# Second pass of a convolution block: the stored chunks' scaling and addition shared among ScalarE, VectorE and GpSimd

### What does this kernel compute?

```python
def _gn(v, G=32, eps=1e-5):                       # group normalisation
    g = v.reshape(B_, G, C_ // G, H_, W_)
    m = jnp.mean(g, axis=(2, 3, 4), keepdims=True)
    s = jnp.var(g, axis=(2, 3, 4), keepdims=True)
    return ((g - m) / jnp.sqrt(s + eps)).reshape(v.shape)

idx = jnp.arange(IN_C)[None, :] + S * jnp.arange(OUT_C)[:, None]
kernel = conv[:, 0, 0][idx]                       # 512 x 512, from 1023 values
out = jnp.einsum('bchw,oc->bohw', _gn(x), kernel)
mean = jnp.mean(out, axis=(0, 2, 3), keepdims=True)
var = jnp.var(out, axis=(0, 2, 3), keepdims=True)
out = (out - mean) * jax.lax.rsqrt(var + EPS) * gamma + beta
x = x + relu(out)
```

### What does the change do?

For each stored chunk, tiles 0 and 1 are scaled with ReLU by ScalarE as before, and GpSimd instead of VectorE adds x to them (`join`). Tiles 2 and 3 are scaled by VectorE with a multiply and an add (`scale_spilled`), and VectorE takes the maximum with 0 in the same instruction as the addition of x (`finish_spilled`). ScalarE does a chunk's two activations together. The tables say beside which of the ten formed chunks each piece stands.

```diff
-RELU_AT = (((0, 0), (0, 1)), ((0, 2), (0, 3)), ((1, 0), (1, 1)), ((1, 2), (1, 3)), ((2, 0), (2, 1)), ((2, 2), (2, 3)),
-           ((3, 0),), ((3, 1), (3, 2)), ((3, 3),), ())
-ADD_AT = {2: 0, 4: 1, 6: 2, 9: 3}
+RELU_AT = (0, 2, 4, 7)
+JOIN_AT = (1, 3, 5, 8)
+SCALE_AT = (0, 2, 5, 7)
+FINISH_AT = (1, 3, 6, 8)
...
+        def spills_at(table, r, start):
+
+            return [spill for spill, at in enumerate(table) if r == max(at, start)]
...
                     if l in SPILLED:
-                        sp.wait_ge(added_spill, 2 * (NSP * j + SPILLED.index(l) + 1))
+                        sp.wait_ge(joined, NSP * j + SPILLED.index(l) + 1)
+                        sp.wait_ge(added_spill, NSP * j + SPILLED.index(l) + 1)
...
-            def add_spilled(j, spill, half):
+            def scale_spilled(j, spill):
+
+                dve.wait_ge(bn_ready, 1)
+                dve.wait_ge(y_back[spill], 16 * (j + 1))
+                for ot in range(CH, CT):
+                    yt = y2_slots[spill][:, ot, :]
+                    last = v.tensor_scalar(yt, yt, bn_a[:, ot:ot + 1], bn_b[:, ot:ot + 1], ALU.mult, ALU.add)
+                last.then_inc(spill_scaled, 1)
+
+            def finish_spilled(j, spill):
 
                 l = SPILLED[spill]
-                tiles = slice(CH * half, CH * half + CH)
-                xk = xbuf[:, l // NCH, tiles, cols(l % NCH)]
-                dve.wait_ge(bn_spill_ready, CT * (NSP * j + spill) + CH * half + CH)
+                xk = xbuf[:, l // NCH, CH:, cols(l % NCH)]
+                dve.wait_ge(spill_scaled, NSP * j + spill + 1)
                 dve.wait_ge(*x_arrival(j, l))
-                v.tensor_tensor(xk, y2_slots[spill][:, tiles], xk, ALU.add).then_inc(added_spill, 1)
+                v.scalar_tensor_tensor(xk, y2_slots[spill][:, CH:], 0.0, xk, ALU.max, ALU.add).then_inc(added_spill, 1)
...
-                    if r + 1 in ADD_AT and not (first and r < 2):
-                        add_spilled(j, ADD_AT[r + 1], 0)
-                    if r in ADD_AT:
-                        if first and r == 2:
-                            add_spilled(j, ADD_AT[r], 0)
-                        add_spilled(j, ADD_AT[r], 1)
+                    for spill in spills_at(SCALE_AT, r, 2 if first else 0):
+                        scale_spilled(j, spill)
+                    for spill in spills_at(FINISH_AT, r, 2 if first else 0):
+                        finish_spilled(j, spill)
...
+            def join(j, spill):
+
+                l = SPILLED[spill]
+                xk = xbuf[:, l // NCH, 0:CH, cols(l % NCH)]
+                pool.wait_ge(bn_spill_ready, NSP * j + spill + 1)
+                pool.wait_ge(*x_arrival(j, l))
+                p.tensor_tensor(xk, y2_slots[spill][:, 0:CH], xk, ALU.add).then_inc(joined, 1)
+
+            def pair2(j, first=False):
                 for r in range(NF):
                     n = NF * j + r
                     pool.wait_ge(sum_hi2_ready, n + 1)
                     p.tensor_tensor(split[:, (NF * j + r) % SPLITS, 1, CT:], x_sum2[:, (NF * j + r) % 2], split[:, (NF * j + r) % SPLITS, 0, CT:],
                                     ALU.subtract).then_inc(sum_lo2_ready, 1)
+                    for spill in spills_at(JOIN_AT, r, 3 if first else 0):
+                        join(j, spill)
                     pool.wait_ge(lo2_ready, n + 1)
...
-            def relu_spilled(j, r):
-
-                for spill, ot in RELU_AT[r]:
-                    if ot == 0:
-                        act.wait_ge(y_back[spill], 16 * (j + 1))
+            def relu_spilled(j, spill):
+
+                act.wait_ge(y_back[spill], 16 * (j + 1))
+                for ot in range(CH):
                     yt = y2_slots[spill][:, ot, :]
-                    a.activation(yt, yt, ACT.Relu, bias=bn_b[:, ot:ot + 1],
-                                 scale=bn_a[:, ot:ot + 1]).then_inc(bn_spill_ready, 1)
+                    last = a.activation(yt, yt, ACT.Relu, bias=bn_b[:, ot:ot + 1], scale=bn_a[:, ot:ot + 1])
+                last.then_inc(bn_spill_ready, 1)
```

More of the change, by code:

```diff
@@ L62, in conv_block_kernel @@
     assert all(sum(a + b for a, b in at) == BLOCKS for at in BLOCKS_AT)
-    assert CT == 4 and FORMED[:2] == [0, 1] and len(RELU_AT) == NF
+    assert CT == 4 and FORMED[:2] == [0, 1] and len(RELU_AT) == NSP
     TRIP_OF = {l: trip for trip, ls in enumerate(TRIPS) for l in ls}
@@ L235, in conv_block_kernel @@
         bn_spill_ready = sem("bn_spill_ready")
+        spill_scaled = sem("spill_scaled")
+        joined = sem("joined")
         added_spill = sem("added_spill")
@@ L799, in _ @@
                 window(j, 1)
-            def pair2(j, first=False, last=False):
+            def join(j, spill):
[5 more added lines that the diff above has]
+            def pair2(j, first=False):
                 for r in range(NF):
@@ L813, in _ @@
             for j in range(1, PAIRS):
-                pair2(j, last=j == PAIRS - 1)
+                pair2(j)
         @block.scalar
@@ L971, in pair2 @@
                         relu(before2, r_before2, 1)
[L972 to L976, removed]
+                    for spill in spills_at(RELU_AT, r, 2 if first else 0):
+                        relu_spilled(j, spill)
                     if first and r == 0:
```

### What did one profiled run look like?

The page is one execution under the profiler, slowest core; times in us unless marked ns, Lnnn a source line. Parts: engine busy times, 40 slices in busy tenths (PEclk is TensorE's granted clock), DMA queues, the critical chain, the costliest instruction groups (busy, mean ns, idle before and its releaser), DMA issues.

```text
span 2691.1 us, 41044 instructions
## 1 busy us (share of the span) xinstructions
PE 2524.1 (94%) x13892; PEld 1356.4 (50%) x13892; DVE 2411.0 (90%) x3895; ACT 2219.1 (82%) x2722; POOL 1627.5 (60%) x740
## 2 busy tenths in 40 slices
PE   1999999999999999999998999999999999998988
PEld 0555555555555555555554444444444444444444
DVE  7898988989898898989856999999999999999998
ACT  4777777777777777777763999999999999999998
POOL 2666666666666666666661555555555555555554
PEclk9999999999999999999999999999999999999999
DMA  8999999999999999999992899999999999999997
GB/s 283 263 280 279 279 276 282 273 282 278 279 277 285 274 273 282 278 277 281 283 269 104 332 376 391 387 375 380 385 388 387 375 389 387 375 381 380 385 383 297
DMA packets 705696, 853.94 MB, mean 317 GB/s; under 512 B 472753, under 2 KB 560945, under 8 KB 705585
## 3 DMA queue, kind: packets, MB, share of 16 engines
q1 hardware_dynamic: 705584, 852.55, 97.7%
HBM read 470.81 MB, written 264.24 MB: 273 GB/s over the span
## 4 chain that ended last, share of the span: by engine, by line
PE 52%; ACT 22%; DMA 9%; DVE 9%; issue 5%; POOL 2%; SPq 1%; DVEq 0%; ACTq 0%
PE ps_all L1045 25%; PE ps_all L1031 9%; PE ps_all L1033 8%; PE ps_all L1032 8%; DMA xbuf<-x 8%; ACT ps_all L947 7%; ACT arena L921 5%; ACT arena L940 3%; ACT arena L935 2%; DVE arena L681 2%; ACT y_sb L956 2%; DVE arena L665 2%; POOL arena L809 2%; DVE arena L676 2%; ACT arena L956 2%
## 5 line engine op out<-in xcount | busy, mean ns | idle before, releaser
L1031 PE MATMUL ps_all<-arena,d_hi 128*128 128x448 f16 x2048 | 732.2, 358 | 96.6 <-DVE ps_all L689 96.6
L1045 PE MATMUL ps_all<-arena 128*128 128x256 f16 (+2 forms) x4480 | 761.5, 321 | 0.7 <-DMA arena<-arena 0.7
L769 POOL TENSOR_TENSOR arena<-xbuf,arena 128x896 f16<-128x896 f32 x224 | 535.6, 2403 | 338.0 <-ACT arena L848 205.7
L1032 PE MATMUL ps_all<-arena,d_hi 128*128 128x448 f16 x2048 | 731.3, 357 | 0.0
L1033 PE MATMUL ps_all<-arena,d_lo 128*128 128x448 f16 x2048 | 730.9, 357 | 0.0
L809 POOL TENSOR_TENSOR arena<-arena 128x896 f16<-128x896 f32 x160 | 302.4, 1890 | 527.6 <-DVE arena L681 527.6
L1045 PEld LDWEIGHTS ps_all<-arena 128*128 128x128 f16 x4480 | 437.4, 98 | 324.0 <-issue 2.1
L833 ACT ACTIVATE xbuf<-xbuf,coef 128x448 f32<-128x448 f32 (+1 forms) x640 | 529.8, 899 | 0.0
L419 DVE BATCH_NORM_STATS2 x_stats<-xbuf 128x6 f32<-128x448 f32 x896 | 488.2, 608 | 9.0 <-DMA xbuf<-x 9.0
L947 ACT ACTIVATE ps_all<-ps_all,bn_b,bn_a 128x448 f32<-128x448 f32 x640 | 420.6, 697 | 6.0 <-PE ps_all L1033 6.0
L806 POOL TENSOR_TENSOR arena<-arena 128x896 f16<-128x896 f32 x160 | 402.8, 2518 | 37.3 <-ACT arena L935 33.6
(11 more groups left out here) (94 smaller groups left out, 2804.0 us busy)
## 6 DMA issues: line engine op xcount, KB each, us to landing
xbuf<-x SPq DMA_DIRECT2D x154, 1792.0 KB, 12.8
out<-xbuf SPq DMA_DIRECT2D x96, 1792.0 KB, 8.8
xbuf<-x SPq DMA_DIRECT2D x140, 896.0 KB, 6.4
y_scratch<-y_sb SPq DMA_DIRECT2D x64, 896.0 KB, 5.9
y_sb<-y_scratch SPq DMA_DIRECT2D x32, 896.0 KB, 10.5
arena<-y_scratch SPq DMA_DIRECT2D x32, 896.0 KB, 12.1
out<-xbuf SPq DMA_DIRECT2D x32, 896.0 KB, 12.5
arena<-arena SPq DMA_TRANSPOSE x128, 9.8
```

The source lines that it names most:

```text
L769: last = p.tensor_tensor(at[:, 1, ct:ct + step], xbuf[:, h, ct:ct + step, unit_cols(u)], at[:, 0, ct:ct + step], ALU.subtract)
L1031: t.matmul(ps, w[0][:, tile], hi, start=(c == 0 and not add), stop=False, skip_group_check=add)
L1032: t.matmul(ps, w[0][:, tile], lo, start=False, stop=False, skip_group_check=add)
L1045: return t.matmul(out, left, right, start=start, stop=False, skip_group_check=True)
```

### What were the times without the change?

| what | value |
|---|---|
| median of 3 runs | 2691.53 us (2691.32 to 2696.33) |
| the profiled execution's own time | 2692.89 us |
| its span in the profile | 2691.1 us |
| TensorE busy | 2524.1 us, 94% |
| VectorE busy | 2411.0 us, 90% |
| ScalarE busy | 2219.1 us, 82% |
| GpSimd busy | 1627.5 us, 60% |
| DMA queue, share of 16 engines | 97.7% |
| clock granted to TensorE, mean | 0.987 |

### What was expected?

The prediction took transfers to bound the second pass's middle, so relief counted only in some 126 us at its start and end: 3 to 5%, taken as 5 us, 2691.5 - 5 = 2686.5 us, 8 in 10 between 2668 and 2700.

### What happened to the run time?

New time over old: 1.0273, so slower.

The kernel after takes 2767.56 us (median of 4 runs, 2765.92 to 2768.50), beside 2692.28 us before: a ratio of 1.0273, 95% interval 1.0260 to 1.0286. It is 75.3 us slower, 4.7 us for each of the 16 pairs of images.

A forecast was written before the change was run, and what follows sets the result against it.

The forecast's parts named there:

- the transfers bound the middle of the pass: Second pass, middle 800 us: DMA engines 0.99 busy at 384 GB/s are the bound, ScalarE and VectorE follow closely.
- ScalarE becomes slack: Second pass: eight activations of about 0.76 us leave ScalarE, 6.1 us per pair of images.
- VectorE hardly changes: Second pass, per pair: VectorE gives up 11.8 us, gets 8.4 to 9.9; GpSimd interference may return 1.5 to 3 us.
- The term for a busier GpSimd: VectorE's SBUF addition costs 1.47 us beside working GpSimd, 1.09 beside idle; a busier GpSimd may return 1.5 to 3 us per pair.
- relief counts at the start and at the end of the pass: Second pass, 80 us at the start and 46 us at the end: faster by 3 to 5%, 4 to 6 us, taken as 5.
- The rival for a slower end: GpSimd's addition delays its second subtraction, VectorE slows beside it: 64 chunks by 0.3 us, 19 us, 2711 us; slower 0.17.
- GpSimd's free time, 33 us per pair: Second pass: GpSimd has 3.3 us free per chunk, against four additions of 2.74 us each, 11 us per pair.

### Why was the prediction wrong?

The forecast was 2686.5 us, 5 us faster than before; the kernel took 2767.6 us, 75 us slower. The main cause of the 75 us: VectorE's instructions in SBUF (those with no operand in PSUM) and GpSimd's exclude each other, each waits to the end of the other's, and the change put new ones of both kinds into a schedule that was nearly full of them. With the new scalings moved away from GpSimd's subtraction and GpSimd's addition cut to 8 of 448 columns, and VectorE's and ScalarE's instructions all kept, the kernel took 2691.3 us in place of 2767.6, as long as before (ratio 0.999, 0.998 to 1.000). Figures per pair of images below are means over ten whole pairs.

- **That the transfers bound the middle of the pass: in agreement with the runs, for the kernel before.** Its DMA engines were 0.99 busy and both engines waited for x. With the two edits above ScalarE had slack, and the time was still that of before, with the DMA at 0.99 again. As VectorE was as busy as before (72.0 and 72.3 us per pair), no run separates the transfers from VectorE as the bound.
- **"ScalarE becomes slack": right.** Its busy time in the 800 us of the middle went from 755 to 672 us. It was worth nothing.
- **"VectorE hardly changes": wrong, and the step that failed.** The sum took the eight new scalings per pair at about 0.50 us, 4.0 us in all, the price of the same shape where GpSimd mostly does not stand beside it. They took 1029 and 1514 ns, 9.9 us per pair. The four combined additions took 1.46 us, 5.8 us, near the top of what was allowed. The untouched scalings that normalise x went from 10.0 to 12.5 us. Given up were 11.8 us of additions. That is 6.4 us more for VectorE, and its busy time per pair indeed rose by 6.4 us, from 72.3 to 78.7.
- **The term for a busier GpSimd was there, and mis-sized.** The prediction read 1.47 us for an addition beside a busy GpSimd and 1.09 for one beside an idle one, and allowed 1.5 to 3 us per pair, as if each engine ran a little slower beside the other. The wait goes to the end of the other's instruction: up to 1.6 us for a scaling that takes 0.5 us unblocked. The new scalings alone lost 5.9 us per pair by it, the normalising ones 2.5.
- **From VectorE to the time.** Before, VectorE had 4.5 us of idle time per pair, 1.8 of it directly for x; after, 2.5 us, 0.7 of it for x. Of the 6.4 us of new busy time that slack took 2.1, and 4.3 us lengthened the pair (76.8 to 81.1 us), while the DMA share fell to 0.94. That is 43.2 us over the ten pairs; the first five lost 23.3 us and the stretch behind the ten 6.6.
- **That relief counts at the start and at the end of the pass, the 5 us of the forecast: wrong too.** The prediction read the 80 us from 1480 us as bound by ScalarE, busy 79.6 of them; the same row has VectorE busy 78.8. After, ScalarE fell to 67.2 us there, VectorE rose to 79.6, and the DMA share fell from 0.88 to 0.82. The end, behind the ten pairs, took 88.9 us in place of 82.2. With the two edits, which take the added blocking away, the end took 82.1 us: even then ScalarE's relief gave almost nothing there.
- **The rival for a slower end** was a late second subtraction of GpSimd and a slower VectorE, 19 us for both. Its second half was the cause, and the loss was four times that size. Its first half was not the main cause: with GpSimd's addition given to VectorE, so that nothing stood in front of that subtraction, the kernel took 2858.5 us. And with that addition cut to 0.29 us but its wait for x kept, it took 2729.1 us, which fell to 2691.3 by moving the scalings alone.
- **GpSimd's free time, 33 us per pair, was read as room for its addition.** It was largely the time in which VectorE did its own work in SBUF: GpSimd waited 3.2 us per chunk for a result of it. With that addition alone moved to GpSimd and nothing new on VectorE, the kernel took 2742.8 us, 50 us more than before: VectorE's normalising scalings went from 540 to 946 ns each, 8.1 us per pair, more than the 5.9 us of additions it had given away.

Still open: why a scaling is blocked, which has only one tensor input in SBUF, and how much the transfers alone would allow.

### What carries over to other kernels?

Before work goes to GpSimd, or new work in SBUF to VectorE, lay the two engines' timelines side by side: idle time of GpSimd is room only where VectorE works in PSUM or waits. (VectorE's addition with an operand in PSUM kept its mean of 1.08 us in all eight kernels.) The mean of an instruction is the price of its place, and a blocked instruction shows as a long busy one, not as idle time; a line whose longest run is several times its shortest, on the same shape, is the sign (0.50 and 2.08 us for the new scalings). A move is judged by the sum over all of VectorE's instructions in SBUF, the untouched ones too.

### What did the runs show that was not expected?

The kernel before was already full of these waits. In each of eight chunks of ten, VectorE's addition of a stored chunk was delayed by one subtraction of GpSimd and delayed the next; in the timeline of the kernel before, VectorE's rows and then GpSimd's:

```profile
2016.17 1.47 DVE L706 TENSOR_TENSOR xbuf<-arena,xbuf 128x896 f32<-128x896 f32 x1
```

```profile
2014.80 1.89 POOL L809 TENSOR_TENSOR arena<-arena 128x896 f16<-128x896 f32 x1 [2.88 <-DVE arena L681]
2016.65 2.75 POOL L806 TENSOR_TENSOR arena<-arena 128x896 f16<-128x896 f32 x1
```

The addition came 0.52 us before the end of one subtraction and took 1.47 us instead of 1.08; the next subtraction started under it and took 2.75 us instead of 1.89. And the order of instructions that are otherwise all the same was worth 79 us: with GpSimd's additions given to VectorE the kernel took 2858.5 us with the scalings under the subtraction, and 2779.7 us with them where GpSimd was idle.
